# Operands and result of a conditional four-layer block in other layouts, and plain f32 for the first two groups' scores

**Profile.** How to read it: one execution, slowest core, us unless ns; L and a number is a source line. 1 busy time by engine, 2 the same in 40 slices (tenths; PEclk the granted TensorE clock), 3 DMA queues, 4 the chain that set the end, 5 groups by cost and what they waited for, 6 DMA issues and landing times.

```text
span 234.4 us, 5365 instructions
## 1 busy us (share of the span) xinstructions
PE 223.5 (95%) x1465; PEld 197.1 (84%) x1465; DVE 139.6 (60%) x408; ACT 137.0 (58%) x344; POOL 58.9 (25%) x94
## 2 busy tenths in 40 slices
PE   7597999999999999999999999999999999999964
PEld 3466998998889988998889988998899988998863
DVE  4887435397258755586258646586358636454484
ACT  3477646466746766566746765566655864547342
POOL 3335304014041312323050412323050502041010
PEclk9769999999999999999999999999999999999999
DMA  2969798903016940389215940499028720303101
GB/s 65 301 196 288 177 294 229 284 12 39 8 43 176 304 65 0 95 276 189 22 56 184 294 48 0 145 273 160 5 67 251 188 31 0 92 3 44 45 1 45
DMA packets 39722, 29.27 MB, mean 125 GB/s; under 512 B 3107, under 2 KB 34347, under 8 KB 39707
## 3 DMA queue, kind: packets, MB, share of 16 engines
q1 hardware_dynamic: 37690, 24.97, 38.7%
q0 software_dynamic: 2016, 4.13, 11.3%
HBM read 24.89 MB, written 2.10 MB: 115 GB/s over the span
## 4 chain that ended last, share of the span: by engine, by line
PE 91%; DVE 3%; DMA 2%; SPq 1%; issue 1%; ACT 1%; DVEq 0%; ACTq 0%
PE ab L1068 12%; PE hb L1043 12%; PE hb L1052 6%; PE ab L1076 6%; PE ab L1075 6%; PE ab L1077 6%; PE hb L1051 6%; PE hb L1050 6%; PE kb L1130 3%; PE kb L1118 3%; PE fb L1021 2%; PE fb L1006 2%; DMA subj_in<-in_L_cond_weight 2%; PE kb L1089 2%; PE kb L1124 1%; PE kb L1104 1%
## 5 line engine op out<-in xcount | busy, mean ns | idle before, releaser
L761 DVE SCALAR_TENSOR_TENSOR h_lo<-hb,h_hi 128x512 fp32r<-128x512 f32 x64 | 43.3, 686 | 45.2 <-ACT h_hi L495 45.2
L495 ACT ACTIVATE h_hi<-hb 128x512 fp32r<-128x512 f32 x64 | 37.3, 600 | 10.8 <-PE hb L1052 10.5
L1068 PEld LDWEIGHTS ab<-h_sel,wo_in 128*128 128x128 f32 x256 | 33.3, 191 | 2.8
L1068 PE MATMUL ab<-h_sel,wo_in 128*128 128x128 f32 x256 | 33.7, 274 | 0.0
L1043 PE MATMUL hb<-x2t,wi_in 128*128 128x128 f32 x256 | 32.9, 278 | 0.5 <-issue 0.5
L1043 PEld LDWEIGHTS hb<-x2t,wi_in 128*128 128x128 f32 x256 | 31.0, 192 | 1.3 <-issue 0.6
L1050 PE MATMUL hb<-x2h,swi_h 128*128 128x512 f32 x64 | 28.4, 444 | 0.0
L1075 PE MATMUL ab<-h_hi,swo_h 128*128 128x512 f32 x64 | 27.0, 423 | 0.0
L408 POOL TENSOR_TENSOR x2l<-x2t,x2h 128x512 fp32r<-128x512 f32 x8 | 10.3, 1290 | 64.0 <-ACT x2h L487 64.0
L1052 PE MATMUL hb<-x2h,swi_l 128*128 128x512 f32 x64 | 25.4, 397 | 0.0
L1077 PE MATMUL ab<-h_lo,swo_h 128*128 128x512 f32 x64 | 25.4, 396 | 0.0
(11 more groups left out here) (217 smaller groups left out, 395.0 us busy)
## 6 DMA issues: line engine op xcount, KB each, us to landing
wi_in<-in_L_cond_wi SPq DMA_DIRECT2D x32, 256.0 KB, 3.6
wo_in<-in_L_cond_wo SPq DMA_DIRECT2D x32, 256.0 KB, 5.5
x_in<-in_x SPq DMA_DIRECT2D x8, 256.0 KB, 5.1
emb_in<-in_L_cond_braak_embed POOLq DMA_DIRECT2D x32, 64.0 KB, 3.4
side_in<-in_fside_BxSxS SPq DMA_DIRECT2D x8, 256.0 KB, 6.3
wsub<-subj_t POOLq DMA_DIRECT2D x31, 64.0 KB, 1.9
out<-out_sb SPq DMA_DIRECT2D x7, 256.0 KB, 2.3
subj_in<-in_L_cond_weight SPq DMA_DIRECT2D x1, 512.0 KB, 4.9
```

The costliest lines, as they stand in the source:

```text
L495: nc.scalar.activation(dst, flat(hb[c % NH]), ACT.Relu).then_inc(h_sb, 1)
L761: nc.vector.scalar_tensor_tensor(out=h_lo[c % NH][:], in0=flat(hb[c % NH]), scalar=0.0, in1=h_hi[c % NH][:].bitcast(F32), op0=ALU.max, op1 ...
L1068: m = nc.tensor.matmul(acc[:, b, :], wo_in[g.p][:, b, k, :], h_sel[c % NH][:, b, :], start=k == 0 and b == 0, stop=k == FC - 1, skip_group ...
```

**Starting point.**

| what | value |
|---|---|
| median of 3 runs | 237.3 us |
| span of the profiled execution | 234.4 us |
| TensorE matmuls busy | 223.5 us, 95% |
| VectorE / ScalarE / GpSimd busy | 139.6 / 137.0 / 58.9 us |
| TensorE in the chain that ended last | 91% |
| first hidden chunk of layer 3 starts | 23.91 us |
| last matmul of the last layer 3 ends, ending begins | 222.09 us |
| moved by DMA | 29.27 MB, 34,347 of 39,722 packets from 512 B to under 2 KB |
| granted TensorE clock, 0 to 24 us | 0.86 of full |
| granted TensorE clock, 24 to 225 us | 1.00 |

**Task.**

```python
# 1: x += softmax over masked scores, pooled; scores = tanh(x @ W1 + b1) @ v, W1 128x32, mask by itok_B_0_2
attn_in = jnp.tanh(jnp.einsum('bsd,da->bsa', hidden, W1) + b1)
scores = jnp.einsum('bsa,a->bs', attn_in, v)
p = jax.nn.softmax(jnp.where(mask, scores[:, None, :], NEG_INF), axis=-1)
pooled = jnp.einsum('bjl,bld->bjd', p, hidden) / cnt[..., None]
# 2: x += subject's own linear layer, weight (8,128,128) and bias picked by itok_B_0_7
y = jnp.einsum('bnh,boh->bno', x, weight[subject_id]) + bias[subject_id][:, None, :]
# 3: x += mixture of a selected expert (wi, wo by itok_B_0_2) and two shared ones, hidden width 512
h = jax.nn.relu(jnp.einsum('bsd,bdf->bsf', x, wi_sel)); eo = jnp.einsum('bsf,bfd->bsd', h, wo_sel)
w = jax.nn.softmax(jax.nn.relu(gate_in @ g1) @ g2, axis=-1)      # gate_in: token 0 of eo, s0, s1
return eo * w[:, 0] + s0 * w[:, 1] + s1 * w[:, 2]
# 4: x += attention with side as key and value, the query shifted by a stage's row (itok_B_0_5)
q = query + bias
attn = jax.nn.softmax(jnp.einsum('bsd,btd->bst', q, key), axis=-1)
return jnp.einsum('bst,btd->bsd', attn, value)
```

**Modification.** The inputs are laid out on the host in the layouts that the kernel's tiles have. x and side are loaded twice, as rows and transposed (`xt_in`, `kt`); the subject weights are loaded transposed, and the identity is added to them on GpSimd for each group; W1, b1 and v come repeated in one tile. `x_turn`, `key_turn`, `x3_turn` and the transposes of the subject weights go. The attention weights are normalised before they are transposed (`p2n`), the last product takes its operands the other way round, and the result leaves as columns. Groups 0 and 1 compute their layer 1 scores in plain f32 (one matmul for z, one `tanh`, one matmul for the scores) rather than in fp32r passes. Two hidden chunks of group 0 run at the end of the opening.

```diff
@@ sync: loads
             def load_x(g):
-                sp.dma_start(x_in[g.p][:],
-                             x[bass.ds(g.n * GS, GS)].rearrange("b s d -> s b d")).then_inc(ld_x[g.p], 16)
+                sp.dma_start(x_in[g.p][:].rearrange("s b d -> s (b d)"),
+                             x[bass.ds(g.n, 1)].rearrange("o s f -> s (o f)")).then_inc(ld_x[g.p], 16)
+
+            def load_xt(g):
+                sp.dma_start(flat(xt_in[g.p]),
+                             xt[bass.ds(g.n, 1)].rearrange("o d f -> d (o f)")).then_inc(ld_xt[g.p], 16)
...
+                sp.dma_start(flat(kt[g.p]),
+                             sidet[bass.ds(g.n, 1)].rearrange("o d f -> d (o f)")).then_inc(ld_kt[g.p], 16)
...
             def front(g):
...
+                early, late = HALVES
+                sp.dma_start(flat(xt_in[g.p], early), xt[0, :, early.start * S:early.stop * S]).then_inc(ld_xt[g.p], 16)
+                sp.dma_start(pack[:], consts).then_inc(ld_pack, 16)
+                sp.dma_start(flat(xt_in[g.p], late), xt[0, :, late.start * S:late.stop * S]).then_inc(ld_xt_late, 16)
+                load_xt(fixed(1))
                 load_x(g)
...
@@ gpsimd
+            def add_residual(g, samples=ALL):
...
+                nc.gpsimd.tensor_tensor(wsub[g.p][:, samples, :], wsub[g.p][:, samples, :],
+                                        ident_wide.to_broadcast([128, count(samples), S]),
+                                        ALU.add).then_inc(wsub_sb, count(samples))
@@ scalar
+            def high_xt(g):
+                act.wait_ge(ld_xt[g.p], 16 * (g.turn + 1))
+                act.wait_ge(z_ps, GS * g.n)
+                nc.scalar.activation(flat(xt_h), flat(xt_in[g.p]), ACT.Identity).then_inc(xth_sb, 1)
 
             def tanh(g, samples=ALL):
                 act.wait_ge(z_ps, GS * g.n + samples.stop)
-                for t in (th, ths):
-                    nc.scalar.activation(flat(t, samples), flat(front_bank(g, samples), samples), ACT.Tanh,
-                                         bias=cols[:, 0:1]).then_inc(th_sb, count(samples))
+                nc.scalar.activation(flat(th_of(g), samples), flat(front_bank(g, samples), samples), ACT.Tanh,
+                                     bias=b1_col).then_inc(th_sb, count(samples))
+                if not g.fresh:
+                    nc.scalar.activation(flat(ths), flat(fb), ACT.Tanh, bias=b1_col).then_inc(ths2_sb, 1)
...
-            def copy_kt(g):
-                act.wait_ge(kt_ps, g.n + 1)
-                nc.scalar.copy(flat(kt), flat(key_bank(g))).then_inc(kt_sb, 1)
-
-            def copy_x3n(g):
-                act.wait_ge(x3n_ps, GS * (g.n + 1))
-                nc.scalar.copy(flat(x3n), flat(kb)).then_inc(x3n_sb, 1)
@@ vector
             def norm2(g, samples=ALL):
                 dve.wait_ge(p2_sb, GS * g.n + samples.stop)
                 nc.vector.reciprocal(rec2[:, samples], sum2[:, samples]).then_inc(rec2_sb, count(samples))
...
+                    nc.vector.tensor_scalar(p2n[:, b, :], p2[:, b, :], rec2[:, b:b + 1], None,
+                                            ALU.mult).then_inc(p2n_sb, 1)
+
+            def result(g):
+                dve.wait_ge(pv_ps, GS * (g.n + 1))
+                nc.vector.tensor_tensor(out_sb[:, bass.ds(g.n * GS, GS), :], kb[:], x3t[:],
+                                        ALU.add).then_inc(out_rdy, GS)
@@ tensor
-            def x_turn(g, samples=ALL):
...
-                    t = nc.tensor.transpose(front_bank(g, samples)[:, b, :], x_in[g.p][:, b, :], ident[:])
-                t.then_inc(xt_ps, count(samples))
 
             def z(g, samples=ALL):
...
+                if g.fresh:
...
+                    nc.tensor.matmul(bank, w1_all, flat(xt_in[g.p], samples),
+                                     start=True, stop=True).then_inc(z_ps, count(samples))
+                    return
...
             def scores1(g, samples=ALL):
...
+                if g.fresh:
+                    pe.wait_ge(th_sb, GS * g.n + samples.stop)
+                    nc.tensor.matmul(bank, identb[:], flat(mask, samples), start=True, stop=False)
+                    nc.tensor.matmul(bank, v_first, flat(th_of(g), samples),
+                                     start=False, stop=True).then_inc(sc_ps, count(samples))
+                    return
...
+            def hid_ahead(g):
+                pe.wait_ge(bias_set, 1)
+                pe.wait_ge(ld_wi[g.p], 16 * GS)
+                for half in HALVES:
+                    pe.wait_ge(x2_sb, half.stop)
+                    for k in range(2):
+                        hid_selected(g, k, half)
...
-            def key_turn(g):
...
-                    t = nc.tensor.transpose(key_bank(g)[:, b, :], side_in[g.p][:, b, :], ident[:])
-                t.then_inc(kt_ps, 1)
-
-            def x3_turn(g):
...
-                    t = nc.tensor.transpose(kb[:, b, :], x3t[:, b, :], ident[:])
-                t.then_inc(x3n_ps, GS)
...
@@ tensor: front
-                for half in HALVES:
-                    x_turn(g, half)
-                columns()
...
-                subjects()
...
+                pe.wait_ge(ld_pack, 16)
+                for half in HALVES:
+                    z(g, half)
+                pe.wait_ge(ident_set, 2)
+                scores1(g, HALVES[0])
+                z(h)
+                scores1(g, HALVES[1])
+                biases()
+                warm(4)
+                pn_turn(g, HALVES[0])
+                warm(2)
+                pn_turn(g, HALVES[1])
+                scores1(h)
+                for half in HALVES:
+                    pooled(g, half)
+                for half in HALVES:
+                    subject(g, half)
+                hid_ahead(g)
@@ tensor: step
-                        if gn is not None:
-                            x_turn(gn)
...
-                    if c == 7:
+                    if c == 6:
                         if gb_ is not None:
                             scores2(gb_)
...
-                            key_turn(gb_)
...
-                            x3_turn(gb_)
@@ host
+        "xt": rows(x.transpose(0, 2, 1)),
+        "sidet": rows(side.transpose(0, 2, 1)),
+        "subj_wt": np.asarray(inputs["L1_cond_weight"]).transpose(0, 2, 1),
+        "wo": wo.reshape(wo.shape[0], -1, 128, d).transpose(0, 2, 1, 3).reshape(wo.shape[0], 128, -1),
...
+    return result.reshape(batch // GS, d, GS, s).transpose(0, 2, 3, 1).reshape(batch, s, d)
```

More of the change, by code:

```diff
@@ L45, in looped, with build @@
     return Group(i * 2 + off, off % 2, i + off // 2)
[L48 to L51, removed]
+def build(nc, x, xt, side, sidet, tokens, consts, subj_wt, subj_b, wi, wo, swi, swo, gate_w, embed, out):
+    NG, S, D = x.shape[0], x.shape[1], xt.shape[1]
+    B = NG * GS
+    A = 128 // GS
+    NSUB = subj_wt.shape[0]
     NEXP, _, F = wi.shape
     NSTAGE = embed.shape[0]
-    NSH = swi.shape[0]
+    NSH = swi.shape[1] // F
     FC = F // 128
-    NG = B // GS
     EX = 1 + NSH
@@ L93, in build @@
         bias = sb("bias", [128, B])
[L94 to L99, removed]
+        pack = sb("pack", [128, 2 * 128 + 2])
+        w1_all, v_first = pack[:, 0:128], pack[:, 128:256]
+        b1_col, v_col = pack[:, 256:257], pack[:, 257:258]
+        w1_h = sb("w1_h", [128, 128], F32R)
+        w1_l = sb("w1_l", [128, 128], F32R)
         zeros = sb("zeros", [128, N], BF16)
@@ L114, in build @@
         swo_l = sb("swo_l", [128, NSH, FC, D], F32R)
-        g1_sb = sb("g1_sb", [128, EX, D])
-        g2_sb = sb("g2_sb", [128, EX])
+        gate_sb = sb("gate_sb", [128, EX * D + EX])
+        g1_sb = gate_sb[:, 0:EX * D].rearrange("p (e d) -> p e d", e=EX)
+        g2_sb = gate_sb[:, EX * D:EX * D + EX]
         x_in = [sb(f"x_in{p}", [128, GS, D]) for p in range(2)]
+        xt_in = [sb(f"xt_in{p}", [128, GS, S]) for p in range(2)]
         wsub = [sb(f"wsub{p}", [128, GS, D]) for p in range(2)]
@@ L123, in build @@
         side_in = [sb(f"side_in{p}", [128, GS, D]) for p in range(2)]
+        kt = [sb(f"kt{p}", [128, GS, S]) for p in range(2)]
         emb_in = [sb(f"emb_in{p}", [128, GS, S]) for p in range(2)]
@@ L173, in build @@
         ab = [bank(f"ab{i}") for i in range(2)]
[L176 to L181, removed]
+        ld_tok, ld_tokb, ld_pack, ld_bias, ld_swi, ld_swo, ld_gate, ld_xt_late = (
+            sem(n) for n in ("ld_tok", "ld_tokb", "ld_pack", "ld_bias", "ld_swi", "ld_swo", "ld_gate", "ld_xt_late"))
@@ L189, in build @@
[L189 to L195, removed]
+        pool_set, sides_set, ident_set, row_set, tokf_set, cnt_set, w1_set, vs_set = (
+            sem(n) for n in ("pool_set", "sides_set", "ident_set", "row_set", "tokf_set", "cnt_set", "w1_set",
+                             "vs_set"))
@@ new lines, in build @@
+        onehot_set, spare_set, kind_set, lo_set, mask_sb, share0_01_sb, share0_23_sb, token0_sb = (
+            sem(n) for n in ("onehot_set", "spare_set", "kind_set", "lo_set", "mask_sb", "share0_01_sb",
```

(178 more changed lines are left out.)

318 lines of the change are left out of this document (110 added, 208 removed).

**Forecast.** TensorE, 95% busy and 91% of the chain of waits, was taken to bound the kernel. From 237.3 us, 8 came off the steady part, 8.4 the opening and 1.2 the ending: 219.7 us, range 214.5 to 225.5.

**Effect.** New time over old: 1.0585, so slower.

The changed kernel takes 252.41 us (median of 4 runs, 250.66 to 252.68), the kernel before beside it 237.66 us: a ratio of 1.0585 with a 95% interval of 1.0553 to 1.0617. It is slower by 14.8 us, where 219.7 was forecast. Where some executions of a kernel lie over 1.5% above its fastest, as two of six do in the first experiment, the ratio is taken over the others.

What follows compares the result with a forecast made beforehand.

Steps and rivals of the forecast that it cites:

- What leaves TensorE in a step leaves the time: In the steps: TensorE bounds the kernel, so removing 20 sets of four transposes at 0.44 us gives 8.9 us.
- 1 us back for new waits: In the steps: 1 us lost to new waits, since second scores move one chunk forward and qt has almost no slack.
- The rival: In seven steps: VectorE and GpSimd become the limit, TensorE waits 2 us each, opening's f32 gain lost; about 239 us; slower 0.02.
- Opening: -8.4: Before the first hidden chunk: scores end near 8 us, not 12.5; chunk starts near 15.5, not 23.9; 8.4 us less.
- Ending: -1.2: In the ending: side transposes, their copy and last transposes go, normalising comes onto the chain; 1.2 us less.
- The plain f32 of groups 0 and 1: In the opening: plain f32 matmuls cost more, 0.9 us for 512 columns, but they are few.

Runs made afterwards that it cites:

- the first experiment: The changed kernel with the p2n products moved on VectorE from behind the tenth h_lo of a step to behind the ninth; ratio 1.0084, about 240.2 us.

**Why the prediction was wrong.**

The change makes the kernel 14.8 us slower (252.4 against 237.7 us) because it puts two waits for VectorE into each full step on TensorE, where there was none. A step grew by 2.36 us, to within 0.01 us the sum of three terms: 1.77 for the one wait and 1.42 for the other, by the runs that took each away, less the 0.84 us that the removed transposes gave once both and a wait in the opening were gone. The larger: the attention weights of layer 4 are now normalised (`p2n`) before they are transposed, and the normalising kept its place in VectorE's program, behind the low part `h_lo` of the tenth hidden chunk, which waits for ScalarE and TensorE. With that part alone in the kernel before, the time rose to 251.3 us; with the normalising moved to behind that of the ninth chunk in the kernel after, it fell to 240.2. The smaller: the addition of the identity, new on GpSimd in each step, collides on VectorE with the `pn` products, which normalise the attention weights of layer 1 and take 2.62 us instead of 1.14; with the addition held until they are done the time was 244.4 us.

- **"What leaves TensorE in a step leaves the time": right in the main, and it hid the failed step.** 20 sets of transposes at 0.44 us were to give 8.9 us. TensorE's busy time did fall, from 223.5 to 216.0 us. With the new waits gone, though, a step was 0.84 us shorter than before and not 1.3. The loss is not due to TensorE having less to do: with every transpose left in place and the normalising alone moved, TensorE waited as long for it (10.1 against 9.8 us).
- **"1 us back for new waits": this is the step that failed.** It was 20.7 us (10.9 for `pn`, of which 1.0 came before the first gate, and 9.8 for `p2n`), and the seven steps together, forecast 8 us shorter, came out 14.05 us longer. The only wait considered was the second scores' for the sum `qt` on GpSimd, and that one never appears among the waits of TensorE. The normalising was put "onto the chain" of the ending alone; in a step it had stood off the path, since its result was wanted only after the last product. The change made it a condition of the transposes, about 4 us earlier, and the rows of VectorE around the `h_lo` of the tenth chunk (2.31 us idle in front of it in the kernel before) were not read with that in mind.
- **The rival, "more GpSimd work and later attention steps become the limit, about 239 us": the the right direction and the right place, at 0.02.** It priced 2 us of waits in each of seven steps and set the gain of the transposes against them (its terms, 14 - 8.9 - 1.2, give about 241 and not 239); measured are some 3.2 us in each of six and an opening that gives nothing. The mechanism was another: no engine became the limit (VectorE is 58% busy, GpSimd 27%), but the order of instructions on VectorE and one collision. And the plain f32 in the opening ran at a granted clock of 1.00.
- **"Opening: -8.4": it gave +0.4 to the first gate.** The scores did end at 8.2 us rather than 12.5. The first hidden chunk before started at 20.30 us, not at 23.91 as the prediction took it (that was the second pair in the chain), and at 16.57 after: -3.7. The first step then gave it back. It idles 3.06 us for the low part of x2, which stands behind an addition on GpSimd that waits for a load, and at a granted clock of 0.60 of full in the 4.3 us after that two sets lose 1.6 us. With that part computed first the time fell to 250.1 us and the first gate came at 41.49 us rather than 43.90.
- **"Ending: -1.2": it was +1.6 us in the two traces**, 14.05 against 12.47. The first `p2n` product there takes 0.78 us beside GpSimd's `qt`, the next, alone, 0.28; TensorE waits 2.3 us for the first of them, where it waited 1.2 us for `p`; and the granted clock in the last 6.9 us is 0.56 of full, against 0.96 in the last 6.4 us before. The last four matmul records take 1.41 us, against 0.84 before. In the kernel before with the normalising alone put first, the ending took 14.09 us as well, at a granted clock of 0.57 in its last 6.8 us: so the normalising, priced as part of a gain, cost the 1.6 us, and the removed transposes gave nothing there. How much of it is the wait and how much the clock, no run took apart.
- **The plain f32 of groups 0 and 1 was priced about right** (0.86 us for 512 columns in the chain) and plays no part, and no wait for any of the doubled loads shows in the steps.

With all three moves together, no work changed, the same kernel takes 230.6 us, 3.1% under the kernel before. So the change without its new waits was worth 7.6 us; the places of three instructions in the programs of VectorE and GpSimd cost 22.

The Trainium skill, page "SBUF — State Buffer", section "Who interferes with whom", says that a VectorE instruction with two SBUF inputs and a GpSimd instruction that reads SBUF contend for a shared port pair, and that the one which comes second is blocked until the first is done. The traces agree: `pn` reads `p` and the identity from SBUF, the one that met the addition took 1.83 us against 0.35, and the product behind it started at 115.7 us, 0.4 us after the addition had ended. Which of the two had started first can't be read, for GpSimd's times are rough.

**What to carry to other kernels.**

When TensorE is full, work taken from it shows up only if every operand is ready that much earlier. So for each instruction that becomes a condition of a matmul, read the row ahead of it in its own engine's program: what does that row wait for, and how long does it idle?

**What the runs showed of the hardware.**

- A 128x128 VectorE product with two SBUF inputs took 0.35 us alone and up to 1.84 us when a 1.28 us GpSimd addition on SBUF ran, in each of the six full steps (1.73 to 1.84 us). In the run that held the addition back, it ran from 110.96 to 112.24 us beside `h_lo`, which takes one operand from PSUM, and neither took longer than usual (0.69 and 1.28 us).
- In the kernel after the clock fell once before the ending: the granted clock was 1.00 before TensorE stood for 3.06 us, and 0.60 on average over the 4.3 us after it resumed, in which sets of eight matmuls took 1.66 and 1.71 us, not 0.89: the lower of its two levels, 1.2 GHz, for most of that stretch. In the run without this wait they took 0.89 us. Where TensorE stood 4.2 us at this place (the run with the normalising moved) the clock fell too, to 0.50 from 26 to 31 us; where it stood 2.78 us (the run with the addition held) it stayed at 1.00. The Trainium skill, page "TensorE: Matmul & The Clock Gate", section "HAM oscillation — how this bites in real kernels", describes a fall to the lower clock after TensorE stood waiting for a load. The two traces with the longer stands agree, though here it waited for a result of GpSimd.
- Less than half the packets (39,722 to 18,064) carried 3.8 MB more, and among the waits of TensorE in the steps of the changed kernel none is for a load.
